# The experts' second product with its operands changed over, in a decoder layer on one core

**Profile.** One profiled execution on the slowest core, in us unless ns is written; L12 is line 12 of the kernel. 1 busy time (PEld: TensorE's weight loads), 2 busy tenths in 40 slices (PEclk: granted clock), 3 DMA queues, 4 the chain that ended last, 5 costly groups with the idle time before them and its releaser, 6 DMA issues.

```text
span 434.2 us, 8377 instructions
## 1 busy us (share of the span) xinstructions
PE 399.4 (92%) x3246; PEld 335.8 (77%) x3246; DVE 228.2 (53%) x626; ACT 151.3 (35%) x315; POOL 144.0 (33%) x232
## 2 busy tenths in 40 slices
PE   8899999878999899989898889999999999999990
PEld 8798678536756676567665568999999999999990
DVE  3779775877568877787886355121322222223110
ACT  3222331325655566545565642212121121212110
POOL 4547321123325555344544625111112211111221
PEclk9999999989999999999999889999999999999997
DMA  7960163736014710173000135599987877871000
GB/s 229 348 146 0 63 171 106 245 85 188 24 48 113 215 43 25 53 218 100 26 26 29 47 115 165 178 381 390 334 269 240 282 237 237 267 261 43 11 20 8
DMA packets 53303, 64.97 MB, mean 150 GB/s; under 512 B 5244, under 2 KB 48173, under 8 KB 53264
## 3 DMA queue, kind: packets, MB, share of 16 engines
q1 hardware_dynamic: 50096, 60.09, 43.8%
q0 software_dynamic: 2304, 3.85, 2.8%
q10 hardware_dynamic: 864, 0.50, 0.4%
HBM read 43.04 MB, written 9.51 MB: 121 GB/s over the span
## 4 chain that ended last, share of the span: by engine, by line
PE 77%; DVE 13%; ACT 3%; issue 3%; DMA 2%; SPq 1%; POOL 1%; ACTq 0%; DVEq 0%; POOLq 0%
PE bank L1424 16%; PE bank L1400 16%; PE bank L1135 7%; PE bank L1221 4%; PE bank L1274 2%; PE bank L1051 2%; PE bank L1061 2%; DVE mx L818 2%; PE bank L1166 2%; PE bank L1200 2%; PE bank L1141 2%; PE bank L1154 2%; PE bank L1412 2%; PE bank L1131 2%; DVE parts L792 2%
## 5 line engine op out<-in xcount | busy, mean ns | idle before, releaser
L516 POOL DMA_INDIRECT out_dram<-region_q x32 | 29.4, 917 | 125.6 <-DVE region_q L986 120.7
L463 POOL TENSOR_SCALAR_AFFINE_SELECT pT<-pT 128x256 f32<-128x256 f32 (+1 forms) x96 | 47.0, 496 | 57.4 <-ACT pT L594 56.0
L594 ACT ACTIVATE pT<-bank 128x512 f32<-128x512 f32 x96 | 55.9, 595 | 20.1 <-PE bank L1200 10.4
L995 DVE TENSOR_SCALAR region_q<-bank 128x480 f32<-128x480 f32 x16 | 10.5, 657 | 80.3 <-PE bank L1400 80.3
L535 ACT ACTIVATE region_q<-bank 128x320 f32<-128x320 f32 (+1 forms) x40 | 18.7, 470 | 92.1 <-PE bank L1424 59.7
L818 DVE TENSOR_REDUCE mx<-bank 128x2 f32<-128x512 f32 x64 | 42.3, 682 | 2.9 <-PE bank L1166 2.7
L1424 PE MATMUL bank<-region_q,region_k 128*128 128x160 f32 x256 | 36.4, 300 | 0.0
L1400 PE MATMUL bank<-region_q,region_k 128*128 128x160 f32 x256 | 36.1, 299 | 0.0
L1400 PEld LDWEIGHTS bank<-region_q,region_k 128*128 128x128 f32 x256 | 35.2, 190 | 0.0
L661 ACT ACTIVATE region_q<-bank 128x480 f32<-128x480 f32 (+1 forms) x32 | 16.1, 504 | 54.7 <-PE bank L1400 54.7
L1424 PEld LDWEIGHTS bank<-region_q,region_k 128*128 128x128 f32 x256 | 35.0, 190 | 0.0
(11 more groups left out here) (189 smaller groups left out, 843.2 us busy)
## 6 DMA issues: line engine op xcount, KB each, us to landing
region_k<-in_L_ffn_w_dram SPq DMA_DIRECT2D x16, 1024.0 KB, 6.8
region_w<-in_L_ffn_w_dram SPq DMA_DIRECT2D x8, 1024.0 KB, 6.4
region_v<-in_L_ffn_w_dram SPq DMA_DIRECT2D x8, 1024.0 KB, 5.6
region_q<-parts SPq DMA_DIRECT2D x48, 128.0 KB, 2.4
region_k<-parts SPq DMA_DIRECT2D x48, 128.0 KB, 2.5
slots<-blank SPq DMA_DIRECT2D x1, 2600.0 KB, 14.8
region_q<-slots SPq DMA_DIRECT2D x16, 162.5 KB, 4.7
cx<-in_ctx_dram SPq DMA_DIRECT2D x4, 512.0 KB, 4.7
```

The source lines that it names most:

```text
L463: pool.affine_select(out=view, in_=view, compare_op=ALU.is_ge, fill=0.0, base=0, pattern=[[0, heads], [1, P]], channel_multiplier=-1).then ...
L516: pool.indirect_dma_start(out=out_rows, out_offset=bass.IndirectOffsetOnAxis(ap=xd[:, e % XR, j, D + 3:REC].bitcast(U32), axis=0), in_=yo[ ...
L594: act.activation(pT[:, n % 6, :], bank[2 + n % 2], ACT.Exp, scale=1.0 / D ** 0.5).then_inc(exp_ok, 1)
```

**Old kernel.**

| What | Before |
|---|---|
| time, median of 3 (us) | 434.85 (434.79 to 437.12) |
| the profiled execution: its own time, its span (us) | 436.13, 434.2 |
| busy share of TensorE, its weight load, VectorE, ScalarE, GpSimd | 92%, 77%, 53%, 35%, 33% |
| chain that ended last: TensorE, VectorE, ScalarE | 77%, 13%, 3% |
| TensorE busy from 300 to 340 us | 40.00 us, at a granted clock of 1.00 |
| bytes moved by DMA from 280 to 300 us, from 300 to 340 us (GB/s) | 382, 287 |

**Computes.**

```python
C = int(CAPACITY_FACTOR * T / E)          # 1.25 * 2048 / 16 = 160 places for each expert
...
dispatch = jnp.einsum('tec,td->ecd', sec_mask, tokens)
h = jax.nn.relu(jnp.einsum('ecd,edh->ech', dispatch, w1))      # 160 x 256 by 256 x 1024
expert_out = jnp.einsum('ech,ehd->ecd', h, w2)                 # 160 x 1024 by 1024 x 256
ans = jnp.einsum('tec,ecd->td', combine_weights, expert_out)
```

**Modification.** The first 128 places of each expert go through a second product whose stationary operand is a 128 x 128 tile of the hidden rows, and whose moving operand is 256 columns of w2, so that its output is rows of places. Each f32 operand is split into a high part (ScalarE, rounded to f32r) and a low part (VectorE, the difference), and three products of one pass are added: high by high, high by low, low by high. The last 32 places of four experts are collected and go through one f32 product together (`remainder`), each expert on 32 partitions of the output. The copy and `back` are gone. Normalising, turning and scattering are done on 128 places and, once in four experts, on the 4 x 32 others. The second product's weights have six slots instead of four, freed by `remainder`; the split weights have two buffers. Expert 0's weights are split during the attention, those of the others one expert ahead.

```diff
+W2R = 6
 XR = 4
+REST = CAP - P
+J = P // REST
+NG = E // J
...
-        xd = cut([XR, 2, REC], F32, HALF)
-        xdn = cut([2, D], F32, HALF)
-        xdT = cut([KD, CAP])
-        hT = cut([FT, CAP])
-        yT = cut([KD, CAP])
-        yo = cut([2, 2, D], F32, HALF)
+        xd = cut([XR, REC])
+        xr = cut([2, REC])
+        xdn = cut([D])
+        xrn = cut([D])
+        yo = cut([2, D])
+        yr = cut([2, D])
+        w2_extra = (cut([FT, D]), cut([FT, D]))
...
+        w2_parts = tuple(stack.enter_context(nc.sbuf_tensor(f"w2_{part}", [P, 2, FT, D], F32R))[:]
+                         for part in ("high", "low"))
+        hT_parts = tuple(stack.enter_context(nc.sbuf_tensor(f"hT_{part}", [P, FT, P], F32R))[:]
+                         for part in ("high", "low"))
+        xdT = sb("xdT", [P, KD, 2 * J, CAP])
+        h_rest = sb("h_rest", [P, 2, FT, J, REST])
...
+            def load_w2(e):
+                if e >= W2R:
+                    sp.wait_ge(rest_pe, (e - W2R) // J + 1)
+                elif e >= 2:
+                    sp.wait_ge(st_pe, 3 * NU * B)
+                sp.dma_start(w2_s[e % W2R], w2[e].rearrange("(j p) d -> p j d", p=P)).then_inc(w2_in[e % W2R], 16)
...
+            def rows_out(rows, place, landed):
+                pool.indirect_dma_start(
+                    out=out_rows, out_offset=bass.IndirectOffsetOnAxis(ap=place.bitcast(U32), axis=0),
+                    in_=rows, in_offset=None, bounds_check=TOK - 1, oob_is_err=False).then_inc(landed, 16)
+
             for e in range(E):
                 pool.wait_ge(yo_ok, e + 1)
-                for j in range(2):
-                    pool.indirect_dma_start(
-                        out=out_rows, out_offset=bass.IndirectOffsetOnAxis(
-                            ap=xd[:, e % XR, j, D + 3:REC].bitcast(U32), axis=0),
-                        in_=yo[:, e % 2, j, :], in_offset=None, bounds_check=TOK - 1, oob_is_err=False
-                    ).then_inc(final_out[e % 2], 16)
-            pool.wait_ge(final_out[0], 32 * (E // 2))
-            pool.wait_ge(final_out[1], 32 * (E // 2))
+                rows_out(yo[:, e % 2, :], xd[:, e % XR, D + 3:REC], final_out[e % 2])
+                if e % J == J - 1:
+                    g = e // J
+                    pool.wait_ge(yr_ok, g + 1)
+                    rows_out(yr[:, g % 2, :], xr[:, g % 2, D + 3:REC], rest_out[g % 2])
...
+            def w2_high(e, n, of):
+
+                f = slice(n * FT // of, (n + 1) * FT // of)
+                if e == 0 and n == 0:
+                    act.wait_ge(pj_pe, 10 * PAIRS)
+                    act.wait_ge(stack_in[PAIRS - 1], STACKED)
+                act.wait_ge(w2_in[e % W2R], 16 * (e // W2R + 1))
+                if e >= 2:
+                    act.wait_ge(y_pe, e - 1)
+                copy(w2_parts[0][:, e % 2, f, :], w2_s[e % W2R][:, f, :]).then_inc(w2_high_ok, 1)
...
+            def turned_rest(g):
+
+                j, o = (1 if g == 0 else 0), J * (g % 2)
+                act.wait_ge(xrT_pe, g + 1)
+                for k in range(KD):
+                    last = copy(xdT[:, k, o + j:o + J, P:CAP],
+                                bank[7][:, k * P:(k + 1) * P].rearrange("p (j c) -> p j c", j=J)[:, j:J, :])
+                last.then_inc(xrT_ok, 1)
...
-                for i in (0, 2):
+                for i in range(3):
+                    f, hidden_rows = hidden_bank(i)
                     act.wait_ge(h_pe, 3 * e + i + 1)
-                    n = 3 if i == 0 else 2
-                    act.activation(hT[:, 3 * i:3 * i + n, :].rearrange("p f c -> p (f c)"),
-                                   bank[1 + i][:, 0:n * CAP], ACT.Relu).then_inc(h_act, 1)
+                    act.activation(hT_parts[0][:, f, :], hidden_rows[:, :, 0:P], ACT.Relu).then_inc(h_high_ok, 1)
+                if e == 0:
+                    w2_high(1, 0, 2)
+                    w2_high(1, 1, 2)
                 if e + 1 < E:
                     turned(e + 1)
-                act.wait_ge(y_pe, e + 1)
-                copy(yT.rearrange("p k c -> p (k c)"), bank[4][:, 0:KD * CAP]).then_inc(yT_ok, 1)
+                    if e == 0 or e % J == J - 1:
+                        turned_rest((e + 1) // J)
+                if 1 <= e < E - 1:
+                    w2_high(e + 1, 0, 2)
+                    w2_high(e + 1, 1, 2)
...
+            def w2_low(e, n, of):
+                f = slice(n * FT // of, (n + 1) * FT // of)
+                dve.wait_ge(w2_high_ok, w2_pieces(e) + n + 1)
+                dve.tensor_tensor(w2_parts[1][:, e % 2, f, :], w2_s[e % W2R][:, f, :],
+                                  w2_parts[0][:, e % 2, f, :].bitcast(F32), ALU.subtract).then_inc(w2_low_ok, 1)
...
+            def finish_rest(g):
+                dve.wait_ge(rest_pe, g + 1)
+                if g >= 2:
+                    dve.wait_ge(rest_out[g % 2], 16 * (g // 2))
+                dve.scalar_tensor_tensor(out=yr[:, g % 2, :], in0=bank[6][:, 0:D], scalar=xr[:, g % 2, D + 2:D + 3],
+                                         in1=xr[:, g % 2, 0:D], op0=ALU.mult, op1=ALU.add).then_inc(yr_ok, 1)
...
             for e in range(E):
+                if e >= 1:
+                    finish(e - 1)
+                    if e % J == 0:
+                        finish_rest(e // J - 1)
                 if 1 <= e < E - 1:
                     normalise(e + 1)
-                dve.wait_ge(h_pe, 3 * e + 2)
-                dve.tensor_scalar(hT[:, 3:6, :].rearrange("p f c -> p (f c)"), bank[2][:, 0:3 * CAP], 0.0, None,
-                                  ALU.max).then_inc(h_dve, 1)
+                    if e % J == J - 1:
+                        normalise_rest((e + 1) // J)
+                for i in range(3):
+                    f, hidden_rows = hidden_bank(i)
+                    dve.wait_ge(h_high_ok, 3 * e + i + 1)
+                    dve.scalar_tensor_tensor(out=hT_parts[1][:, f, :], in0=hidden_rows[:, :, 0:P], scalar=0.0,
+                                             in1=hT_parts[0][:, f, :].bitcast(F32), op0=ALU.max, op1=ALU.subtract
+                                             ).then_inc(h_low_ok, 1)
+                    dve.tensor_scalar(h_rest[:, (e // J) % 2, f, e % J, :], hidden_rows[:, :, P:CAP], 0.0, None, ALU.max
+                                      ).then_inc(h_rest_ok, 1)
                 if e == 0:
                     normalise(1)
-                if e >= 1:
-                    finish(e - 1)
+                    normalise_rest(0)
+                if e + 1 < E:
+                    w2_low(e + 1, 0, 2)
+                    w2_low(e + 1, 1, 2)
             finish(E - 1)
+            finish_rest(NG - 1)
...
             def hidden(e):
                 pe.wait_ge(xdT_ok, e + 1)
+                if e >= 1:
+                    pe.wait_ge(xrT_ok, e // J + 1)
+                    pe.wait_ge(h_rest_ok, 3 * e)
                 pe.wait_ge(w1_in[e % WR], 16 * (e // WR + 1))
                 for f in range(FT):
                     for k in range(KD):
                         last = pe.matmul(bank[1 + f // 3][:, (f % 3) * CAP:(f % 3 + 1) * CAP],
-                                         w1_s[e % WR][:, k, f * P:(f + 1) * P], xdT[:, k, :],
+                                         w1_s[e % WR][:, k, f * P:(f + 1) * P], xdT[:, k, e % (2 * J), :],
                                          start=(k == 0), stop=(k == KD - 1), skip_group_check=True)
                     if f % 3 == 2 or f == FT - 1:
                         last.then_inc(h_pe, 1)
 
-            def back(e):
-                pe.wait_ge(yT_ok, e + 1)
-                if e >= 1:
-                    pe.wait_ge(yo_ok, e)
-                for j in range(2):
-                    for k in range(KD):
-                        last = pe.transpose(bank[5][0:HALF, j * D + k * P:j * D + (k + 1) * P],
-                                            yT[:, k, j * HALF:(j + 1) * HALF], ident)
-                last.then_inc(z_pe, 1)
-
             def outward(e):
-                pe.wait_ge(w2_in[e % WR], 16 * (e // WR + 1))
-                for k in range(KD):
-                    for f in range(FT):
-                        if k == 0 and f in (0, 6):
-                            pe.wait_ge(h_act, 2 * e + 1 + (f == 6))
-                        if k == 0 and f == 3:
-                            pe.wait_ge(h_dve, e + 1)
-                        last = pe.matmul(bank[4][:, k * CAP:(k + 1) * CAP], w2_s[e % WR][:, f, k * P:(k + 1) * P],
-                                         hT[:, f, :], start=(f == 0), stop=(f == FT - 1), skip_group_check=True)
+
+                if e >= 2:
+                    pe.wait_ge(yo_ok, e - 1)
+                dst = bank[4 + e % 2][:, 0:D]
+                for i in range(3):
+                    rows = range(3 * i, min(3 * i + 3, FT))
+                    pe.wait_ge(h_high_ok, 3 * e + i + 1)
+                    if i == 0:
+                        pe.wait_ge(w2_low_ok, w2_pieces(e + 1))
+                    for f in rows:
```

(168 more changed lines are left out.)

18 lines of the change are left out of this document (10 added, 8 removed).

**Effect.** New time over old: 0.964, so faster.

The changed kernel takes 421.06 us (median of 4 runs, 419.52 to 423.42) against 434.92 us before (median of 4); the ratio is 0.964, 95% interval 0.9597 to 0.9682. Timed again it took 420.27 us, ratio 0.9618 (0.9562 to 0.9674). It is faster by more than was forecast: the two medians are 13.9 us apart, the ratio makes 15.7 us of the 434.92 us (its interval 13.8 to 17.5 us), and the forecast was 8.4 us. The profiled execution took 419.52 us, with a span of 417.8 us, 16.4 us less than the 434.2 us of before.

The account below looks back on a forecast made before the run. The prediction took TensorE to bound the experts, the only stage changed: 10 us saved over sixteen experts and about 1.5 us in the tail, against 1 us for expert 1's wait and 1 us in the attention; 426.5 us, range 420.5 to 434.

Parts of the forecast that it names:

- Together 4.37 + 3.04 + 1.05 + 0.35 = 8.8 us, 0.65 us less per expert, 10 us for sixteen: Experts' stage: TensorE's first product, second product, remainder share and turns add up to 8.8 us, against 9.45 us before.
- expert 1's wait: Start of the experts' stage: expert 1 waits for more ScalarE copies, a loss of 1 us.
- First product: Experts, TensorE: the first product, 4.35 us before the change, enters the forecast sum at 4.37 us.
- Second product: Experts, TensorE: 24 one-pass products of 256 columns at 0.127 us each, 3.04 us, replace the old 4.39 us.
- Share of the remainder: Experts, TensorE: 64 records at an estimated 0.065 us, 4.2 us for four experts, 1.05 us for one.
- Turns: Experts, TensorE: turns take about 0.35 us per expert; turn-back and next slots' turn took 0.71 us before.
- Splits do not stop TensorE: Experts: DVE's whole load is some 5 us of an expert's 8.8; next weights' split runs an expert ahead.
- Loads have slack: Experts' weight loads: the fourth expert's remainder frees four slots, and the next is needed about 12 us later.
- Four column groups side by side: Remainder on TensorE: its four column groups run side by side, giving 4.2 us for four experts.
- way to a slower kernel: Remainder: groups not side by side, about 13 us per four experts, 36 us more, kernel 460 us; slower overall, chance 0.13.
- Cost in the attention: Attention: expert 0's weights are split among DVE's attention work, a loss of 1 us.
- The tail: Kernel's end: copy, turn-back, one half of the residual sum and one scatter leave, about 1.5 us less.

**Why the prediction was too cautious.**

**The cause.** TensorE is the limit of the experts before and after, and the change makes its work shorter by 1.05 us an expert, 9.45 to 8.40 us; from the first expert's first product to the last sum that is 16.44 us. The gain has two parts, and the second needs the first. With the operands changed over and the last 32 places of four experts taken together, but all of it in f32 and nothing split, the kernel took 425.95 us, ratio 0.9763; the changed kernel on the same chip took 420.27 us, ratio 0.9618. Of 434.92 us that is 10.3 us of 16.6 us. Three one-pass products in place of the f32 one bring the rest: an expert, without its remainder, takes 7.43 us in place of 8.02 us, 9.4 us for sixteen, of which about 4 us are lost again because the first expert begins later (275.54 us against 271.32 us), in part by the splits of its weights in the attention and in part by where the granted clock fell in that run. The one-pass products alone, with w2 still stationary, made the kernel slower, 460.61 us, ratio 1.0515: 48 products of 160 columns cost 0.1125 us each, 5.40 us, more than the 4.39 us of the f32 ones, and an expert took 10.85 us. The changeover makes them 24 products of 256 columns, which take hardly more each, 0.120 us.

**The step that failed: "Together 4.37 + 3.04 + 1.05 + 0.35 = 8.8 us, 0.65 us less per expert, 10 us for sixteen".** This is the sum of an expert's TensorE terms. The mechanism was right, and the sum was mis-sized; the experts' stage gave 16.4 us, not 10 (9 with the 1 us that was priced for expert 1's wait). First product: 4.37 forecast, 4.34 measured. Second product: 3.04 forecast, 2.95 measured. Share of the remainder: 1.05 forecast, 0.90 measured. Turns: 0.35 forecast, 0.19 measured (0.14, and 0.21 more once in four experts). That is 0.43 us of error on 8.4, but the gain is the small difference of two large numbers, and it grew from 0.65 to 1.05 us. The rates of the second product and of the remainder had been taken from busy time divided by records, and busy time holds the end of the last record too: a row of 24 records that begin 0.12 us apart and are drawn 0.28 us long is busy for 24 x 0.12 + 0.16 = 3.04 us, yet its successor can begin after 2.88 us. The remainder's price came from a mixture of 128 and 256 columns, 0.051 us a record, and was raised to 0.065 us for a measured 0.056 us. The turns' 0.35 us named no row; the kernel before turned the next places in 0.28 us. Every rounding went the same way. The predicted time then stood another 1.1 us above the sum of its own terms (434.85 - 10 - 1.5 + 2 = 425.4 us).

**Splits do not stop TensorE: right.** VectorE was busy 23.68 of the 40 us from 340 us on, 5.0 us for an expert, as forecast, and TensorE waited for less than 1 us in the whole stage, all of it in the first two experts. What the splits did cost they cost in the attention, below.

**Loads have slack: right.** No wait of TensorE for a transfer is left in the experts' stage.

**Four column groups side by side: right, and it carries the change.** The prediction's way to a slower kernel was that they would not run together; it priced that at 460 us, from 13 us for 64 records. With all four put on one group the same 64 records took 14.00 us in place of 3.66 us, and the kernel 462.99 us. The Trainium skill's page "TensorEngine Tiling (Array Packing)", section "Key Properties", says that tiles operate independently and can run their products in parallel; these runs agree, for f32 products with stationary data that changes each time.

**Cost in the attention: 1 us forecast, 2.57 us measured.** Splitting expert 0's weights there puts 0.68 us pieces in front of two VectorE steps that TensorE waits for; waits of 0.34 and 1.17 us became 1.21 and 1.68 us, and the granted clock fell to 0.81 and 0.76 behind them, which cost 1.6 us more, 3.03 us in all. The kernel before lost clock later and gave part of that back, and new turns and a wait of 0.56 us for the first experts' rows, which the forecast did not price, took some again: 2.57 us is the net. With the four pieces moved 24 to 27 steps later those two waits were as short as before and the clock behind them was full; the kernel took 419.13 us beside 420.27 us in a repeated run of the changed kernel, no gain clear of the runs' spread, and a new wait of 1.38 us had come, whose cause no run shows. Expert 1's wait for inputs was forecast at 1 us: the starts of the first two experts are 1.64 us further apart than the regular 7.43 us; in the kernel before they were 0.32 us further apart than 9.45 us. The change cost 1.3 us there.

**The tail: 1.5 us forecast.** From the start of VectorE's last sum to the end it is 2.53 us shorter (9.41 to 6.88 us): one sum of 0.48 us and one scatter in place of two each. The copy and the turn-back ahead of it are gone too and are counted in the experts' 16.4 us.

**What to carry to other kernels.**

Before splitting an f32 product into one-pass products, look at how many columns move for each stationary tile: here a product of 160 columns took 0.1125 us and lost, one of 256 columns took 0.120 us and won, so here the operand with more columns should move. Leftover rows of several small matrices can go on column groups of their own in one bank; here that took a quarter of the time on one group. Take a record's price from the distance between starts in the timeline, not from busy time over count, when the gain is a small difference of large sums.

**What the runs showed of the hardware.**

- A one-pass record with a new 128 x 128 stationary tile took 0.1125 us at 160 columns and 0.120 us at 256; from 160 to 256 columns it grew by 0.0075 us. In the attention the same kind of record took 0.229 us at 512 columns, so there 256 columns more cost 0.109 us, which would be 0.041 us for 96; the 160 columns are held up by something else. The Trainium skill's page "TensorE: Matmul & The Clock Gate", section "LDWEIGHTS (loading the stationary operand)", gives a load time of columns / 1.2 ns, an estimate of 107 ns for 128 columns; the measured 0.1125 us agrees to 6 ns. By that rule 48 records take 5.1 us, an estimate, more than the 4.39 us of the f32 product. That the load is what holds the records up is inferred; no run changed it alone.
- f32 products of the same shapes left two records each: 0.137 us a record at 160 columns, 0.216 us at 256. Both lie above 0.1125 us, so in the kernel before no such limit was to be seen.
- Records of 32 stationary columns, f32 and 256 moving columns: 0.056 us each on four column groups, 0.218 us on one (13.93 us for 64).
- Behind two waits of TensorE of 1.21 and 1.68 us the granted clock fell to 0.81 and 0.76; with those waits at 0.34 and 1.17 us it stayed at 1.00 there.
- The four first runs of the changed kernel differ in time as they do in mean granted clock: at 0.99 they took 419.52 and 419.71 us, at 0.98 it was 422.42 and 423.42 us. A difference of 1 us between single runs of this kernel is no evidence.
